# Weight quantization on one engine, one-step attention output and separate norm passes in a transformer layer on eight cores

### Which function is being tuned?

```python
def elu_plus_one(x): return jax.nn.elu(x) + 1.0
def absmean_quant(w):
    scale = jnp.mean(jnp.abs(w))
    mask = (jnp.abs(w) >= scale * 0.7).astype(w.dtype)
    return jnp.sign(w) * mask
# attention: x (4, 4096, 2048), 16 heads of 128, 4 heads of keys and values
sq, sk = elu_plus_one(q), elu_plus_one(k)
kv    = jnp.einsum('bhsd,bhse->bhde', sk, v)
qkv   = jnp.einsum('bhsd,bhde->bhse', sq, kv)
norm  = jnp.einsum('bhsd,bhd->bhs', sq, sk.sum(axis=2))
x = layernorm(x + (qkv / (norm[..., None] + 1e-6)) @ Wo.T)
# feed-forward: w1 (8192, 2048), w2 (2048, 8192)
h = gelu(x @ absmean_quant(w1).T + b1)
x = layernorm(x + h @ absmean_quant(w2).T + b2)
```

### What does the change do?

Four parts. In the query stage one function does the whole of the attention output of a tile, with one PSUM bank in place of two for the product and one for the norm row; the broadcast matmul now directly follows the norm of the same tile. In the feed-forward block all 512 pieces are quantized by the two VectorE instructions, with two intermediate tiles in place of one. The bias addition of the down projection moves from ScalarE to VectorE. The first norm of the next token tile is a loop of its own, after the output norm of all 16 blocks. Besides, the Abs of the scale jobs writes in place, and a constant is built by four small instructions.

```diff
-                         e.activation(Eb9, s2, AF.Abs, accum_out=a2),
+                         e.activation(s2, s2, AF.Abs, accum_out=a2),
...
-    def emit_qkv_B():
-        nonlocal rbc_free
-        if not qkv_pend:
-            return
-        ic, t, qp, j, tqkv, tr = qkv_pend.pop(0)
-        tbc = p.op("tensor", lambda e, o=PB[4].ap(), l=ones_k1.ap(),
-                   r=row(2 + j):
+    def emit_qkv(ic, t):
+        nonlocal qkv_free, nrm_free, rbc_free
...
+        tqkv = p.op("tensor", lambda e, o=PB[2].ap(), l=kv_l, r=sq_t:
+                    e.matmul(o, l, r, start=True, stop=True),
+                    waits=[sq_toks[ic][t], t_kv_ev, qkv_free], inc=sT)
+        tnrm = p.op("tensor", lambda e, o=PB[3].ap()[0:1, :], l=ks_l, r=sq_t:
+                    e.matmul(o, l, r, start=True, stop=True),
+                    waits=[nrm_free], inc=sT)
...
+        tu = p.op("scalar", lambda e, o=u_r, a=PB[3].ap()[0:1, :],
+                  b=c_eps_at.ap():
+                  e.activation(o, a, AF.Ln, bias=b),
...
+        tr = p.op("scalar", lambda e, o=r_r, a=u_r, s2=c_none.ap():
+                  e.activation(o, a, AF.Exp, scale=s2),
+                  waits=[st_["c_none"]], inc=sC)
+        tbc = p.op("tensor", lambda e, o=PB[4].ap(), l=ones_k1.ap(), r=r_r:
                    e.matmul(o, l, r, start=True, stop=True),
                    waits=[tr, rbc_free], inc=sT)
...
             sq_toks[ic][t] = m4_
-            emit_qkv_B()
             if ic >= 1:
                 emit_qkv(ic - 1, t)
...
+        bl = qres["rr"] % 2
         stage = Esl(5 + sl)
+        btile = Esl(9) if bl == 0 else Esl(2)
...
-        if cform:
...
-            ts1 = p.op("scalar", lambda e, o=s1, a=stage, b=tneg:
-                       e.activation(o, a, AF.Sign, bias=b),
...
-            ts2 = p.op("scalar", lambda e, o=s2, a=stage, b=tpos:
-                       e.activation(o, a, AF.Sign, bias=b), inc=sC)
-            qres["stage_free"][sl] = ts2
-            tad = p.op("vector", lambda e, o=s1, a=s1, b=s2:
-                       e.tensor_add(o, a, b), waits=[ts2], inc=sV)
-            tqv = p.op("scalar", lambda e, o=dst, a=s1:
-                       e.activation(o, a, AF.Sign),
-                       waits=[tad] + list(dst_waits), inc=sC)
...
+        tb = p.op("vector", lambda e, o=btile, a=stage, b2=tneg:
+                  e.tensor_single_scalar(o, a, b2, ALU.is_le),
+                  waits=[tok_d, thr_done, qres["b_free"][bl],
+                         sqprev if first else None,
+                         abs_guard if first else None], inc=sV)
+        qres["lastB"] = tb
+        tqv = p.op("vector", lambda e, o=dst, a=stage, s2=tpos, b2=btile:
+                   e.scalar_tensor_tensor(o, a, s2, b2, ALU.is_ge, ALU.subtract),
+                   waits=[tb] + list(dst_waits), inc=sV)
...
     for t in range(NT):
-        for dc in (range(DC) if t == 0 else []):
-            emit_ln1_dc(t, dc)
+        for dc in range(DC):
+            x1d = Bfap[:, dc * 512:(dc + 1) * 512]
...
+            tld = dma("sync", x1d, y1s[t, dc],
+                      waits=[y1_wr[t][dc], x1_free[dc],
...
+            ta1 = p.op("vector", lambda e, o=Esl(0), a=x1d, b=Abc1(t):
...
+            ta2 = p.op("vector", lambda e, o=x1d, a=Esl(0), b=Bbc1(t):
...
+            x1bf_ready[dc] = p.op("vector", lambda e, o=x1b, a=x1d:
+                                  e.tensor_copy(o, a), inc=sV)
...
-            tv1 = p.op("scalar", lambda e, o=Esl(0), a=PB[2 + par].ap(),
+            tv1 = p.op("vector", lambda e, o=Esl(0), a=PB[2 + par].ap(),
                        b=b2_sb.ap()[:, dc:dc + 1]:
-                       e.activation(o, a, AF.Identity, bias=b),
-                       waits=[tmm, t_b2, ytmp_free], inc=sC)
+                       e.tensor_scalar(o, a, b, None, ALU.add),
+                       waits=[tmm, t_b2], inc=sV)
...
             x1_free[dc] = wr
             out_last = wr
             x1_ready[dc] = None
-            if t + 1 < NT:
-                emit_ln1_dc(t + 1, dc)
```

More of the change, by code:

```diff
@@ L164, in build_nc @@
     tot_sb = nc.alloc_sbuf_tensor("tot_sb", [1, 4], F32)
+    c_mu = nc.alloc_sbuf_tensor("c_mu", [1, 1], F32)
     PB = [nc.alloc_psum_tensor(f"PB{i}", [128, 512], F32) for i in range(8)]
@@ L205, in build_nc @@
     st_["F0"] = p.op("vector", lambda e, a=Fst.ap(): e.memset(a, 0.0), inc=sV)
+    p.op("vector", lambda e, a=c_mu.ap(): e.memset(a, 1.0), inc=sV)
+    p.op("vector", lambda e, a=c_mu.ap():
+         e.tensor_scalar_add(a, a, float(2.0 ** -29)), inc=sV)
+    p.op("vector", lambda e, a=c_mu.ap():
+         e.tensor_scalar_add(a, a, -1.0), inc=sV)
+    st_["c_mu"] = p.op("vector", lambda e, a=c_mu.ap():
+                       e.tensor_scalar_mul(a, a, float(2.0 ** 29) * CD7),
+                       inc=sV)
     t_ones_sv = None
@@ L366, in build_nc @@
     q_free = [None, None]
-    qkv_free = [None, None]
-    nrm_free = [None, None]
-    rbc_free = None
+    qkv_free = nrm_free = rbc_free = None
     attnT_tok = [None] * 16
@@ L375, in build_nc @@
     thr_done = None
-    qkv_pend = []
-    def emit_qkv_B():
-        nonlocal rbc_free
-        if not qkv_pend:
-            return
-        ic, t, qp, j, tqkv, tr = qkv_pend.pop(0)
-        tbc = p.op("tensor", lambda e, o=PB[4].ap(), l=ones_k1.ap(),
-                   r=row(2 + j):
+    def emit_qkv(ic, t):
+        nonlocal qkv_free, nrm_free, rbc_free
+        kvh = ic // 4
+        kv_l = kvsb.ap()[:, kvh * 129: kvh * 129 + 128]
+        ks_l = kvsb.ap()[:, kvh * 129 + 128: kvh * 129 + 129]
+        sq_t = sq_tile(ic, t)
+        tqkv = p.op("tensor", lambda e, o=PB[2].ap(), l=kv_l, r=sq_t:
[4 more added lines that the diff above has]
+                    waits=[nrm_free], inc=sT)
+        qkv_last_mm[ic] = tnrm
+        j = (ic * NT + t) % 2
+        u_r, r_r = row(0 + j), row(2 + j)
+        tu = p.op("scalar", lambda e, o=u_r, a=PB[3].ap()[0:1, :],
+                  b=c_eps_at.ap():
+                  e.activation(o, a, AF.Ln, bias=b),
+                  waits=[tnrm, uro[j], st_["c_eps_at"],
+                         t_bkr if ic == 0 else None,
+                         t_bvr if ic == 0 else None], inc=sC)
+        nrm_free = tu
+        tr = p.op("scalar", lambda e, o=r_r, a=u_r, s2=c_none.ap():
+                  e.activation(o, a, AF.Exp, scale=s2),
+                  waits=[st_["c_none"]], inc=sC)
+        tbc = p.op("tensor", lambda e, o=PB[4].ap(), l=ones_k1.ap(), r=r_r:
                    e.matmul(o, l, r, start=True, stop=True),
@@ L394, in emit_qkv_B @@
                    o=Bbf[:, ic * 2048 + t * 512: ic * 2048 + (t + 1) * 512],
-                   a=PB[2 if qp == 0 else 5].ap(), b=Esl(0):
+                   a=PB[2].ap(), b=Esl(0):
                    e.tensor_mul(o, a, b), waits=[tqkv], inc=sV)
-        qkv_free[qp] = tdv
+        qkv_free = tdv
         if t == NT - 1:
             attnT_tok[ic] = tdv
[L401 to L430, removed]
     for ic in range(16):
@@ L495, in build_nc @@
             p.op("vector", lambda e, o=tot_sb.ap()[0:1, 2:3],
-                 a=tot_sb.ap()[0:1, 0:1]: e.tensor_scalar_mul(o, a, CD7),
-                 inc=sV)
+                 a=tot_sb.ap()[0:1, 0:1], b=c_mu.ap()[0:1, 0:1]:
+                 e.tensor_mul(o, a, b), inc=sV)
             p.op("vector", lambda e, o=tot_sb.ap()[0:1, 3:4],
-                 a=tot_sb.ap()[0:1, 1:2]: e.tensor_scalar_mul(o, a, CD7),
-                 inc=sV)
+                 a=tot_sb.ap()[0:1, 1:2], b=c_mu.ap()[0:1, 0:1]:
+                 e.tensor_mul(o, a, b), inc=sV)
             p.op("vector", lambda e, o=Fst.ap()[:, 0:512]: e.tensor_copy(o, o),
@@ L573, in build_nc @@
                            waits=[wo_tok[dc], attnT_tok[icc], wo_free[par],
-                                  thr_done if (dc == 0 and t == 0) else None,
-                                  attnT_tok[15] if (dc == 0 and t < 2)
-                                  else None],
+                                  thr_done if (dc == 0 and t == 0) else None],
                            inc=sT if icc == 15 else None)
@@ L672, in build_nc @@
     out_last = None
-    qres = {"rr": 0, "stage_free": [None] * 4, "b_free": None,
+    qres = {"rr": 0, "stage_free": [None] * 4, "b_free": [None, None],
             "wr_w1": [[None] * 4 for _ in range(64)],
-            "wr_w2": [[None] * 16 for _ in range(16)], "lastB": None,
-            "lastV": None, "usedC": False, "usedV": False}
+            "wr_w2": [[None] * 16 for _ in range(16)], "lastB": None}
     gwr_w1 = [[], []]
@@ L689, in quant_piece @@
             tpos, tneg = thr.ap()[:, 1:2], thr.ap()[:, 0:1]
-            cform = (pc512 % 4) == 1
         else:
@@ L693, in quant_piece @@
             tpos, tneg = thr.ap()[:, 3:4], thr.ap()[:, 2:3]
-            cform = (pc512 % 8) in (1, 4, 6)
         tok_d = dma("sync", stage, srcw,
@@ L697, in quant_piece @@
                            stats_guard if first else None])
-        if cform:
[L699 to L702, removed]
```

(70 more changed lines are left out.)

### Where does the old version spend its time?

How to read it: one execution, slowest core, us unless ns; L and a number is a source line. 1 busy time by engine, 2 the same in 40 slices (tenths; PEclk the granted TensorE clock), 3 DMA queues, 4 the chain that set the end, 5 groups by cost and what they waited for, 6 DMA issues and landing times.

```text
span 5126.4 us, 42451 instructions; the slowest of 8 cores (5089.4 to 5126.4 us)
## 1 busy us (share of the span) xinstructions
PE 3021.8 (59%) x11722; PEld 1210.7 (24%) x11722; DVE 1410.9 (28%) x2520; ACT 1105.2 (22%) x1697; POOL 422.1 (8%) x774
## 2 busy tenths in 40 slices
PE   2454555498665344444444443199950999609996
PEld 0122221132222011111111111034420444203442
DVE  0122223364333433333344443200122001230013
ACT  0344434432001122222233331011000110001100
POOL 1000000000111011111122221000000000000000
PEclk8777777698888577777767766599975999759998
DMA  9655654412334155555555452244421444214442
GB/s 173 171 175 170 181 148 118 119 21 48 98 99 122 48 134 131 130 135 132 138 167 172 152 167 91 70 140 150 154 76 63 140 151 153 82 62 136 148 155 107
DMA packets 215230, 644.61 MB, mean 126 GB/s; under 512 B 30674, under 2 KB 34770, under 8 KB 202708
## 3 DMA queue, kind: packets, MB, share of 16 engines
q1 hardware_dynamic: 161716, 486.66, 32.2%
q0 software_dynamic: 53280, 155.24, 11.0%
HBM read 578.87 MB, written 100.66 MB: 133 GB/s over the span
## 4 chain that ended last, share of the span: by engine, by line
PE 40%; DMA 27%; DVE 15%; ACT 9%; issue 7%; DVEq 1%; POOL 1%; ACTq 0%; SPq 0%; POOLq 0%
PE PB L797 17%; PE PB L852 16%; DMA arnE<-w 11%; DMA arnE<-xt 5%; DMA arnC<-w1q 4%; PE PB L442 4%; DVE arnC L725 3%; ACT arnE L262 3%; DMA out<-arnB 3%; DMA arnB<-y1s 2%; DVE arnE L721 2%; ACT arnE L704 2%; ACT arnE L708 2%; PE PB L386 1%; DVE arnE L711 1%
## 5 line engine op out<-in xcount | busy, mean ns | idle before, releaser
L797 PE MATMUL PB<-arnB,arnC 128*128 128x512 bf16 x4096 | 1055.3, 420 | 963.1 <-DVE arnC L725 435.3
L852 PE MATMUL PB<-arnA,arnC 128*128 128x512 bf16 x4096 | 953.4, 398 | 324.2 <-DVE arnC L725 290.5
L797 PEld LDWEIGHTS PB<-arnB,arnC 128*128 128x128 bf16 x4096 | 419.8, 106 | 1602.9 <-issue 1251.3
L852 PEld LDWEIGHTS PB<-arnA,arnC 128*128 128x128 bf16 x4096 | 414.0, 102 | 863.1 <-issue 423.9
L865 DVE TENSOR_TENSOR arnB<-arnE,arnB 128x512 f32<-128x512 f32 x64 | 44.3, 692 | 1462.2 <-ACT arnE L861 1462.2
L806 ACT ACTIVATE arnA<-PB,b_sb 128x512 bf16<-128x512 f32 x256 | 175.9, 687 | 1095.4 <-PE PB L797 1095.4
L262 ACT ACTIVATE arnE<-arnE 128x1024 bf16<-128x1024 f32 x256 | 270.6, 1057 | 416.0 <-DMA arnE<-w 352.6
L572 PE MATMUL PB<-arnB,arnC 128*128 128x512 bf16 x1024 | 281.3, 439 | 133.1 <-DVE arnE L589 131.1
L725 DVE SCALAR_TENSOR_TENSOR arnC<-arnE,thr 128x512 bf16<-128x512 f32 x352 | 264.5, 751 | 78.2 <-DVE arnE L721 43.2
L442 PE MATMUL PB<-arnA,arnC 128*128 128x512 bf16 x1024 | 245.8, 396 | 13.6 <-DMA arnC<-wq 9.9
L711 DVE TENSOR_TENSOR arnE<-arnE 128x512 bf16<-128x512 bf16 x160 | 68.1, 425 | 549.3 <-ACT arnE L708 546.8
(11 more groups left out here) (151 smaller groups left out, 2032.3 us busy)
## 6 DMA issues: line engine op xcount, KB each, us to landing
arnE<-w SPq DMA_DIRECT2D x256, 512.0 KB, 4.3
arnE<-w SPq DMA_DIRECT2D x512, 256.0 KB, 3.9
arnC<-w1q SPq DMA_DIRECT2D x192, 512.0 KB, 3.3
arnC<-w2q SPq DMA_DIRECT2D x96, 1024.0 KB, 5.1
w1q<-arnC POOLq DMA_DIRECT2D x256, 128.0 KB, 4.2
w2q<-arnC POOLq DMA_DIRECT2D x256, 128.0 KB, 3.8
arnE<-xt POOLq DMA_DIRECT2D x64, 256.0 KB, 4.0
y1s<-arnE POOLq DMA_DIRECT2D x64, 256.0 KB, 2.4
```

Of the source, the lines that this page charges most:

```text
L797: e.matmul(o, l, r, start=s, stop=z),
L852: e.matmul(o, l, r, start=s, stop=z),
```

### How long did it take before?

| what | value |
|---|---|
| time, median of 2 runs | 5126.16 us (5125.2 to 5127.12) |
| the profiled execution: its own time; its span on the slowest core | 5127.94 us; 5126.4 us |
| PE (TensorE matmul) busy | 3021.8 us, 59% |
| DVE (VectorE) busy | 1410.9 us, 28% |
| ACT (ScalarE) busy | 1105.2 us, 22% |
| chain that ended last | PE 40%, DMA 27%, DVE 15%, ACT 9%, issue 7% |
| granted TensorE clock, mean of the cores | 0.790 to 0.799 |
| broadcast matmul of the reciprocal, 1x512 (L386), mean | 722 ns |
| load of a 256 KB weight piece, issue to landing, median | 3.9 us |
| first up projection in the chain of waits, first and last step | starts at 1761.24 and 2515.52 us |
| first down projection in the chain of waits, first and last step | start at 2545.58 and 3125.93 us |
| 700 to 1000 us (query stage with scale jobs), PE busy of each 100 us | 62.02, 57.41, 57.11 us |
| 2800 to 2900 us (first down projection), data moved | 178 GB/s at a DMA share of 0.56 |

### Did it help?

The kernel now needs 7.3% less time.

The kernel after the change takes 4749.21 us (median of 11 runs, 4723.28 to 4953.81) against 5132.74 us before (median of 10, 5123.36 to 5262.91): a ratio of 0.9268, 95% interval 0.923 to 0.9306. The profiled execution took 4736.89 us; its slowest core spans 4735.3 us. In some executions one die shows a lower clock and the time is some per cent longer: the ratios leave these out, the medians and ranges hold all executions.

A forecast was written before the change was run, and what follows sets the result against it. The prediction took weight-piece loads to bound the first up projection after the change. Its terms, -330 - 50 - 245 + 160 = -465 us, gave 4660 us, range 4530 to 4830.

The forecast's parts named there:

- Quantization: First up projection: with all pieces on VectorE, matmuls and quantization overlap; 64 steps save about 330 us.
- bound by loading weight pieces: First up projection: four staging buffers with a 3.9 us load allow one piece per 1.6 to 1.75 us, 6.4 to 7 us a step.
- First down projection: Quantizing w2: a step falls from 38.7 us to 35.5 us, 50 us saved.
- Changes of token tile: Three changes between token tiles: separate norm loops replace TensorE's 161 us idle by nearly 80 us, saving 245 us.
- the new 80 us: Each change of token tile: 15 us statistics, 24 us output norm, 35 us first norm and a few for loads.
- Query stage: Attention output tiles: the broadcast matmul waits for its own tile's Ln and Exp; 100 plus 60 us lost, 160 in all.
- a clock that "may fall": Query stage: the granted clock, 1.00 at 99% busy, may fall; no separate size given.
- The other 32: Query-stage units with scale jobs: the loss is partly hidden by the jobs, 60 us.
- The way to end slower: Memory at 178 GB/s: 2.2 us a piece, with 200 us lost in the query stage, 5270 us; slower by over 2%: 0.03.

### Why was the prediction right in direction and 90 us too low?

**The main cause.** The change took away two places where an engine, in its program order, stood in front of work that could not be ready yet, and brought in one. The two removed are worth about 335 and 311 us, the new one costs 265 us: 5126.4 - 335 - 311 + 265 = 4745, and with -10 from the rest the span of 4735.3 us. Each was also measured by itself. With only the quantization moved to VectorE the kernel before took 4768.93 and 4788.49 us, about 334 us less; with only the first norm in its own loop it took 4810.26 us, about 302 us less; with the old query stage put back the kernel after took 4486.6 and 4472.24 us, 633 us less than the kernel before. As 334 and 302 make 636, nothing measurable is left for the moved bias addition and the small edits together.

**Quantization, said to save 330 us in the first up projection: right, 310 us.** The reason given was that the Signs stand behind a Gelu that waits for the step's matmuls, so that matmuls and quantization alternate. With all Signs kept, and all four pieces of a step only issued one step ahead of that Gelu, the stage, from its first to its last matmul, fell from 759 to 479 us (453 with the change) and the kernel to 4834.99 us. The prediction also said that the stage would then be bound by loading weight pieces, 6.4 to 7 us a step. A step takes 462.3/64 = 7.2 us, a little above that. Loading is the largest part of the stage's chain of waits, 52.7%, but not all of it: VectorE waits 70.2 us for pieces, its largest wait there, and is itself busy 314.6 of 453 us.

**First down projection, said to save 50 us: right in kind, 26 us.** 575.5 us make 36.0 us a step, where 35.5 were forecast; the step of before had been read off the chain of waits as 38.7 us, while the stage's 601.2 us over 16 steps give 37.6. In a small difference of two large terms, an error of 1 us a step is a third of it.

**Changes of token tile, said to save 245 us: right mechanism, 311 us.** The new cost was forecast as nearly 80 us and came as 58.7 us of gap and 16.7 us of a longer up projection, 75 us. The old cost was the mis-sized term. The prediction took PE's last idle time, 161 us, which begins only after the broadcast matmuls of the norm, yet counted some 15 us of statistics, which come before them, into the new 80 us. From the last down-projection matmul to the first of the next up projection the old gap was 177.7 to 181.5 us. That the fault was the reload issued too shortly before its use, and not the interleaving, was shown by the same interleaving four blocks apart: VectorE's waits for reloads at the first change of token tile fell from 100.0 to 0.6 us, the kernel to 4827.13 us (ratio 0.9434).

**Query stage, said to lose 160 us: the mechanism was right, the size was not; this is the step that failed.** It lost 265 us. For the 32 tiles without scale jobs 3.1 us each were forecast, 2.4 of it the wait for Ln and Exp and the remaining 0.7, as it seems, for a clock that "may fall". Measured are 9.8 us a tile in place of 5.2: 2.9 us of wait, in which the Ln starts only 1.3 us after its norm matmul, behind another exponential on ScalarE, and 1.7 us because the 16 q matmuls take 5.31 us in place of 3.63 at a granted clock of 0.77 on average, where it had been 1.00. Together with a longer tile now and then these 32 tiles and their tail went from 195.5 to 349.2 us, 154 us more. The other 32 lost 111 us in place of 60: only one wait in four hides behind the scale jobs, and their matmuls slow down too. The clock's part was shown by filling the wait with 12 useless matmuls a tile: nothing else was edited, the broadcast still came no earlier after its norm matmul, the clock of the tiles without scale jobs went to 1.00, such a tile went from 9.8 to 8.1 us, and the kernel from 4749.21 to 4616.93 us, 92 us of it in the query stage. So about a third of this loss (92 of 265 us) was the clock and the rest the wait; in the 32 tiles without scale jobs the clock was 57 of the 154 us, and 32 waits of 2.9 us make 93. The Trainium skill, "TensorE: Matmul & The Clock Gate", section "What's actually happening", says that "the default state is throttled, and activity releases the throttle"; this case's traces agree, 0.77 with PE busy 106.65 of 150 us and 1.00 with 145.70 of 150.

**The way to end slower, memory bound at the 178 GB/s of before: it did not come.** The first up projection moved 221 GB/s. The 178 GB/s were what the old order asked for, not what the memory could give: at that reading the DMA engines were busy 0.56.

The four errors add up to the miss: 20 + 24 - 66 + 105 = 83 us, against 4749 - 4660 = 89. That it is no larger is in part luck: the saving at the changes of token tile was 66 us larger than forecast and hid almost half of the other three errors, 149 us together. Without it the time would have been about 4815 us, near the upper end of the stated range of 4530 to 4830.

### What carries over to other kernels?

Engines run their instructions in program order, so before dividing work among engines, ask of every instruction what stands in front of it and when that can be ready; work for the next step has to be issued ahead of the instruction that waits for this step, and a reload far enough ahead of its use. (The Trainium skill states it for the queues of ScalarE and VectorE and for matmuls in "PSUM — Partial Sum Buffer", section "Engine vs sequencer instructions"; the alternation of Gelu and Signs here is that rule at 12 us a step.) A short wait put into a dense stretch of matmuls can cost more than its length (here 1.7 us of slower matmuls beside 2.9 us of wait, in every tile): price it with the slower clock for all the matmuls around it. And measure a gap from the last useful matmul, not from the last instruction of the engine.

### What had not been expected of the hardware

- In the tiles without scale jobs a wait of 2.9 us in a unit of 9.8 us was enough to have the granted clock at 0.77 on average; with the same wait filled by matmuls it was 1.00 there, and 768 superfluous matmuls made the kernel about 2.7% faster (0.9019/0.9268), 1.9% of it in the query stage (92 us) and the rest unexplained.
- With 221 GB/s and a DMA share of 0.83 in the first up projection, the load of a 256 KB weight piece took a median of 4.3 us over the whole kernel, against 3.9 us with the old order, which moved 133 GB/s in that stage.
- Ln and Exp of a single row of 512 took 0.68 and 0.72 us, as long as an activation of a whole 128x512 tile (0.63 to 0.69 us). Together they are 1.4 us of the 2.9 us between the norm matmul and the broadcast; another 1.3 us pass before the Ln starts.
